# Dense mixture of an AdaLN/FFN stack: the third token tile's pair of rows summed, turned and given its logits later in the first tile

## The chip, the cores and the metric

One Trainium2 chip, one NeuronCore. The metric is the device time of one execution of the whole program in microseconds; 3 runs of the kernel before are shown by their median and range. TensorE is called PE below, VectorE DVE, ScalarE ACT, GpSimd POOL, and SyncE, which issues most of the transfers, SP.

## The reference, cut to what matters

The program is a stack of four layers on x of shape (8, 512, 256), 4096 tokens in all. Each layer adds to x the output of a "cond" part followed by an "ffn" part. The change lies in the ffn of the second layer, a dense mixture of 8 experts: all experts are computed for every token, and only their weights are sparse (the top 2 of 8).

```python
x_norm = x / jnp.maximum(jnp.linalg.norm(x, axis=-1, keepdims=True), eps)
logits = jnp.einsum('bsd,ed->bse', x_norm, c_norm) + jnp.einsum('bsd,ed->bse', x, w_route)
gates = _top_k_softmax(logits, TOP_K)                      # 2 of 8, else 0
h = jax.nn.gelu(jnp.einsum('bsd,edh->bseh', x, w1) + b1, approximate=False)
expert_out = jnp.einsum('bseh,ehd->bsed', h, w2) + b2      # 256 -> 128 -> 256 per expert
out = jnp.einsum('bse,bsed->bsd', gates, expert_out)
```

Its input x here is the output of the second layer's cond part: a shared expert plus 2 routed experts per token. The routed experts' weighted rows lie in DRAM in two halves (first choice, second choice) and are fetched, added in a pair, turned and added to the shared expert's output before the mixture can start on a tile.

## The kernel before, in words

Tokens are held with features on the partitions: `XT` (x) and `HT` (the mixture's input) are 128 partitions x 2 halves x 4096 tokens. The mixture runs over `NTILE` = 8 tiles of `TILE` = 512 tokens, and in each over the `E` = 8 experts. Every engine has its own program, written out in order by hand; nothing schedules them but semaphores.

For expert f of tile j:

- PE, `mixture_up(j, f)` (L2012): 2 matmuls of HT by the expert's up weights into bank f % 4 (each float32 matmul shows as 2 in the trace).
- ACT, `mixture_hidden(j, f)` (L751): GELU of that bank into `hid[f % 4]`.
- DVE, in `mixture_tile(j)` (L1441): `hid` times `g1`, the gate of that expert for each token, spread over all partitions. It is called the product f here.
- PE, the down-step (L2056): 2 matmuls of `hid` by the down weights, summed over the 8 experts in banks 4 and 5. It comes `LAG` = 2 steps behind the up-step. The sum in banks 4 and 5 is started by `bias_sum` (L2031): the biases of the experts (8 partitions) times the turned gates `g1T`.
- DVE (L1458): banks 4 and 5 added to `XT` at the end of the tile.

Beside it, two tiles ahead, the input of tile j + 2 is made:

- SP, `load_pair` (L458): the two halves of the pair's rows, 512 KB each, into `ypair` (in WB).
- DVE, `sum_pair` (L1272): the halves are added. PE, `turn_pair` (L1861): 8 transposes into banks 6 and 7. DVE, `add_turned` (L1278): these are added to HT; this lets `x_added` rise.
- ACT, `square` (L852): squares of HT for the norm. PE, `logits2` (L1985 and L1988): 4 matmuls into bank 7. ACT, `logits_copy` (L860). PE, `turn_logits` (L1997): 4 transposes into bank 6. DVE, `scores` (L1385).
- ACT, `norm_sqrt` (L864); DVE, `choose2` (L1389 to L1395, with L1171 to L1177 twice: 16 small operations that pick the top 2); ACT, `gate_exp` (L868); DVE, `gates` (L1399 to L1402).
- PE, `turn_gates` (L2003) into bank 6; ACT, `gates_copy` (L875); SP, `store_gates` (L486) to DRAM, then `load_gates` (L493 and L494): the same gates back, once to every partition (2 MB, `g1`) and once turned (16 KB, `g1T`). They raise `g_loaded`.

Tiles 0 and 1 have their inputs made before the loop, with the up-steps 0 to 3 of tile 0 in between. On SP the loads stand in the order gates of tile j, then pair of tile j + 2. On DVE, `mixture_tile(0)` begins with

```python
if ahead:
    sum_pair(1, j + 2)
dve.wait_ge(g_loaded[j % 2], j // 2 * 32 + 32)
```

so the first product of a tile stands behind the sum of the pair two tiles on. On PE, the loop of a tile places `turn_pair` of tile j + 2 at step 1, `logits2` at step 4 and `turn_logits` at step 6, and `turn_gates(j + 1)` at step 5 in tile 0 and at step 0 elsewhere. Tile 0's up-steps 0 to 3 are already done, so that in its steps 0 and 1 PE has only `turn_pair(2)`.

Of the kernel before, what the change touches and what calls it, by code (L numbers as in the profile page):

```python
# [38 lines left out]
NTILE = NTOK // TILE  # L39
# [24 lines left out]
def build_program(nc, t, out):  # L64
    ctx = ExitStack()
    with ctx:
# [3 lines left out]
        def sem(name):  # L70
            return ctx.enter_context(nc.semaphore(name))
# [220 lines left out]
        weighted, crow_psum, x_added = (sem(n) for n in ("weighted", "crow_psum", "x_added"))  # L292
# [380 lines left out]
        def _(act):  # L673
# [172 lines left out]
            def square(j):  # L846
                act.wait_ge(x_added, NTILE + j + 1)
                if j:

                    act.wait_ge(logit_psum, NBLK + NTILE + j)  # L850
                for k in range(KD):
                    i = nc.scalar.activation(sq[:, k], HT[:, k, cols(j)], ACT.Square)  # L852
                i.then_inc(sq_ready, 1)

            def logits_copy(j):
                act.wait_ge(logit_psum, NBLK + NTILE + j + 1)
                if j:

                    act.wait_ge(logit_turned, j)
                nc.scalar.copy(gate_logitT, banks[7][0:RL]).then_inc(logitT_ready, 1)  # L860
# [9 lines left out]
            def gates_copy(j):  # L870
                act.wait_ge(gT_psum, j + 1)
                if j >= 2:

                    act.wait_ge(gates_stored, 16 * (j - 1))
                nc.scalar.copy(gT[:, j % 2], banks[6][0:NSUB * E, 0:P]).then_inc(gT_ready, 1)  # L875

            def mixture_hidden(j, f):
                hidden(ffn[2], f % RING, j * E + f, ACT.Gelu, v1b[:, f:f + 1], "act_hid")
# [12 lines left out]
            for j in range(NTILE):  # L891
                for f in range(E):
                    if j or f >= RING:
                        mixture_hidden(j, f)
                    if f == (1 if j else 5) and j + 1 < NTILE:
                        gates_copy(j + 1)
                    if j + 2 < NTILE:
                        if f == 3:
                            square(j + 2)
                        if f == 5:  # L900
                            logits_copy(j + 2)
                        if f == 7:
                            norm_sqrt(j + 2)
                            gate_exp(j + 2)
# [91 lines left out]
        def _(dve):  # L996
# [390 lines left out]
            def choose2(j):  # L1387
                dve.wait_ge(gate_act, 2 * j + 1)
                link(V.tensor_scalar(q_z, q_n, 1e-12, None, ALU.max))  # L1389
                link(V.reciprocal(q_x, q_z))  # L1390
                link(V.tensor_tensor(q_tmp, g_raw[:, :, 0:E], wide(q_x), ALU.mult))
                link(V.tensor_tensor(q_log, q_tmp, g_raw[:, :, E:2 * E], ALU.add))
                top2(q_log, NSUB, q_m1, q_p1, q_mask1, q_m2, q_p2, q_mask2, q_eq, q_tmp, q_sel)
                link(V.tensor_tensor(q_mask1, q_log, wide(q_m2), ALU.is_ge))
                V.tensor_tensor(q_sel, q_log, wide(q_m1), ALU.subtract).then_inc(gate_step, 1)  # L1395
# [37 lines left out]
            def mixture_tile(j):  # L1433

                ahead = j + 2 < NTILE
                if ahead:
                    sum_pair(1, j + 2)
                dve.wait_ge(g_loaded[j % 2], j // 2 * 32 + 32)
                for f in range(E):
                    dve.wait_ge(S["act_hid"], j * E + f + 1)  # L1440
                    V.tensor_tensor(hid[:, f % RING], hid[:, f % RING], g1[:, j % 2, f], ALU.mult).then_inc(S["hid_ready"], 1)  # L1441
                    if j:
                        conv_tap(j - 1, f)
                    if j == 0 and f == RING - 1:
                        choose2(1)
                        gates(1)
                    if ahead:
                        if f == 2:
                            add_turned(1, j + 2)
                        if f == 6:  # L1450
                            scores(j + 2)
                        if f == 7:
                            choose2(j + 2)
                            gates(j + 2)
                dve.wait_ge(S["hid_used"], (j + 1) * E + RING)
                for m in range(KD):
                    x_t = XT[:, m, cols(j)]
                    ins = V.tensor_tensor(x_t, x_t, banks[4 + m][:], ALU.add)  # L1458
                ins.then_inc(S["out_free"], 1)
                dve.wait_ge(S["out_free"], j + 2)  # L1460
                dve.sem_inc(S["out_done"], 1)
# [73 lines left out]
            with dve.Fori(0, B // 2) as j2:  # L1535
                for i in range(2):
                    j = j2 * 2 + i
# [77 lines left out]
        def _(pe):  # L1615
# [383 lines left out]

            def turn_gates(j):  # L2000
                pe.wait_ge(gates_ready, j + 1)
                pe.wait_ge(x_added, NTILE + j + 1)
                nc.tensor.transpose(banks[6][0:NSUB * E, 0:P], g_w[:, j % 2].rearrange("p e s -> p (e s)"), ident[:]).then_inc(gT_psum, 1)  # L2003

            S = ffn[2]
# [20 lines left out]
            for j in range(NTILE):  # L2026

                def bias_sum():
                    pe.wait_ge(g_loaded[j % 2], j // 2 * 32 + 32)
                    for m in range(KD):  # L2030
                        nc.tensor.matmul(banks[4 + m][:], v2b[:, half_of(m)], g1T[:, j % 2], start=True, stop=False)  # L2031

                def gate_work(f):
                    if f == (0 if j else 5) and j + 1 < NTILE:
                        turn_gates(j + 1)
                    if f == 1 and j + 2 < NTILE:
                        turn_pair(1, j + 2)
                    if f == 4 and j + 2 < NTILE:
                        logits2(j + 2)
                    if f == 6 and j + 2 < NTILE:  # L2040
                        turn_logits(j + 2)

                for f in range(E + LAG):
                    if f < E:
                        if j or f >= RING:
                            mixture_up(j, f)
                        gate_work(f)
                    h = f - LAG
                    if h == 0:

                        pe.wait_ge(S["out_free"], j + 1)
                        bias_sum()
                    if h >= 0:
                        pe.wait_ge(S["hid_ready"], j * E + h + 1 + RING)
                        for m in range(KD):
                            last = nc.tensor.matmul(banks[4 + m][:], v2[:, h, half_of(m)], hid[:, h % RING],  # L2056
                                                    start=False, stop=h == E - 1)
                        last.then_inc(S["hid_used"], 1)
# [86 lines left out]
            with pe.Fori(0, B // 2) as j2:  # L2145
                for i in range(2):
                    j = j2 * 2 + i
# [104 lines left out]
```

## Time and profile before

| | us |
|---|---|
| median of 3 runs | 3025.03 (3024.31 to 3025.57) |
| the profiled execution, time | 3022.2 |
| its span | 3020.3 |
| PE busy | 2734.6 (91% of the span) |
| DVE busy | 1448.9 (48%) |
| ACT busy | 861.3 (29%) |
| the mixture's down-steps, L2056, first to last start | 2324.9 to 2596.3 |

The times of an instruction are from the start of the span. A number in square brackets at the end of a timeline's row is the idle time of that engine before it, with what ended it. The granted clock is a share of TensorE's full speed: 1.00 is 2.4 GHz, 0.50 is 1.2 GHz. The change touches only the first of the mixture's 8 tiles, about 2308 to 2355 us.

### The profile page before, as it was taken

What the parts mean: (1) busy time and instruction counts of PE and PEld (TensorE: products, weight loads), DVE (VectorE), ACT (ScalarE), POOL (GpSimd) and SP (SyncE); (2) the same over time, 40 slices, a digit from 0 to 9 for tenths busy, and PEclk for the clock granted to TensorE, in tenths of its full rate; (3) what the DMA queues carried; (4) which work ended last, traced back from release to release, by engine and by line L of the source; (5) the groups of instructions that cost most, each with busy time, mean ns of one, the idle gap of its engine ahead of it and who ended that gap; (6) DMA issues with size and microseconds to landing.
All of it is one profiled execution on the core that took longest, in us unless ns stands there. A gap on an engine that the chain in (4) does not pass through costs nothing.

```text
span 3020.3 us, 72228 instructions
## 1 busy us (share of the span) xinstructions
PE 2734.6 (91%) x27894; PEld 2099.7 (70%) x27894; DVE 1448.9 (48%) x7485; ACT 861.3 (29%) x2744; POOL 411.1 (14%) x481
## 2 busy tenths in 40 slices
PE   7998888889888888879999999799997999998787
PEld 5776777777777777768888888455783334486476
DVE  5665666566666665641111111466443566743622
ACT  2222222222222222222222222111452332433332
POOL 1001000000000000001111111222441000002233
PEclk9999999999999999999999999899998999999989
DMA  9992000000001000036656665421443421000123
GB/s 315 383 356 83 10 10 10 10 10 6 10 10 38 10 10 10 10 108 203 200 184 198 202 188 183 155 78 51 126 140 119 168 105 58 1 0 1 40 84 101
DMA packets 219801, 300.64 MB, mean 100 GB/s; under 512 B 58072, under 2 KB 161088, under 8 KB 218112
## 3 DMA queue, kind: packets, MB, share of 16 engines
q1 hardware_dynamic: 200256, 246.16, 24.7%
q0 software_dynamic: 17344, 48.78, 4.5%
q8 instruction: 190, 3.11, 0.4%
q10 hardware_dynamic: 1920, 1.84, 0.2%
q14 instruction: 91, 0.75, 0.1%
HBM read 169.69 MB, written 127.04 MB: 98 GB/s over the span
## 4 chain that ended last, share of the span: by engine, by line
PE 78%; DVE 8%; issue 5%; ACT 5%; DMA 2%; POOL 1%; another core or an unknown queue 0%; SPq 0%; POOLq 0%; DVEq 0%; ACTq 0%
PE bank L1659 20%; PE bank L1827 9%; PE bank L1839 9%; PE bank L1646 8%; ACT gate_r L718 3%; DVE rhpart L1133 3%; PE bank L1911 3%; PE bank L2012 3%; PE bank L2056 3%; PE bank L2128 2%; PE bank L1962 2%; PE bank L1973 2%; PE bank L2219 2%; PE bank L2231 2%; PE bank L2105 2%
## 5 line engine op out<-in xcount | busy, mean ns | idle before, releaser
L1659 PE MATMUL bank<-h_high,WB 128*128 128x8 f16 x9216 | 418.7, 169 | 64.2 <-issue 32.5
L1659 PEld LDWEIGHTS bank<-h_high,WB 128*128 128x128 f16 x9216 | 339.1, 105 | 170.0 <-DVE h_high L1149 78.2
L1659 PE MATMUL bank<-rhpart,WB 128*128 128x8 f16 x6144 | 287.7, 171 | 88.3 <-DVE rhpart L1133 88.2
L1659 PEld LDWEIGHTS bank<-rhpart,WB 128*128 128x128 f16 x6144 | 242.2, 106 | 133.8 <-DVE rhpart L1133 131.4
L1827 PE MATMUL bank<-WA,WB 128*128 128x256 f32 x1248 | 310.0, 381 | 5.3 <-DMA WA<-in_L_ffn_b 5.3
L1839 PE MATMUL bank<-WB,hid 128*128 128x256 f32 x1248 | 313.8, 379 | 0.0
L1659 PE MATMUL bank<-h_low,WB 128*128 128x8 f16 x4608 | 298.6, 171 | 0.2
L1646 PE MATMUL bank<-XT,WB 128*128 128x128 f32 x768 | 295.3, 481 | 0.0
L1827 PEld LDWEIGHTS bank<-WA,WB 128*128 128x128 f32 x1248 | 238.6, 191 | 38.6 <-issue 5.7
L767 ACT ACTIVATE hid<-bank,b_up 128x256 f32<-128x256 f32 x312 | 148.0, 474 | 395.3 <-PE bank L1827 394.0
L1839 PEld LDWEIGHTS bank<-WB,hid 128*128 128x128 f32 x1248 | 234.2, 190 | 30.3
L1227 DVE TENSOR_TENSOR y_dest<-WA,pad_row 128x2 uint32<-128x2 f32 x78 | 12.5, 161 | 484.1 <-PE bank L1814 484.1
L627 POOL DMA_INDIRECT expert_rows<-WA,y_dest x156 | 149.6, 959 | 589.9 <-DVE WA L1251 488.9
L718 ACT ACTIVATE gate_r<-bank 128x16 f32<-128x16 f32 x512 | 93.7, 183 | 467.9 <-PE bank L1659 463.8
L1659 PEld LDWEIGHTS bank<-h_low,WB 128*128 128x128 f16 x4608 | 212.5, 106 | 12.8
L1149 DVE TENSOR_TENSOR_SCAN h_high<-mix_times,mix_plus 128x32 f16<-128x32 f32 x512 | 115.0, 225 | 178.7 <-ACT mix_plus L722 177.2
L1646 PEld LDWEIGHTS bank<-XT,WB 128*128 128x128 f32 x768 | 192.7, 312 | 0.7
L722 ACT ACTIVATE mix_plus<-bank 128x16 f32<-128x16 f32 x512 | 94.7, 185 | 311.6 <-PE bank L1659 308.9
L603 POOL TENSOR_TENSOR hid<-GB,unscale 128x128 f32<-128x128 f32 x64 | 29.3, 458 | 1114.7 <-DVE GB L1150 678.8
L1133 DVE SCALAR_TENSOR_TENSOR rhpart<-gate_r,GB 128x16 f16<-128x16 f32 x384 | 67.4, 176 | 151.6 <-ACT gate_r L718 147.4
L2056 PE MATMUL bank<-hid,WA 128*128 128x512 f32 x256 | 122.1, 611 | 0.0
L2012 PE MATMUL bank<-HT,WA 128*128 128x512 f32 x256 | 119.7, 593 | 0.0
(361 smaller groups left out, 4176.1 us busy)
## 6 DMA issues: line engine op xcount, KB each, us to landing
WB<-in_L_ffn_w SPq DMA_DIRECT2D x78, 1024.0 KB, 7.2
tile_rows<-WA SPq DMA_DIRECT2D x32, 2176.0 KB, 20.9
WA<-tile_rows SPq DMA_DIRECT2D x78, 272.0 KB
GB<-gates SPq DMA_DIRECT2D x8, 2048.0 KB
WA<-expert_rows SPq DMA_DIRECT2D x16, 512.0 KB
WB<-expert_rows SPq DMA_DIRECT2D x16, 512.0 KB
WA<-in_L_ffn_b SPq DMA_DIRECT2D x40, 128.0 KB, 8.2
picked_out<-WA SPq DMA_DIRECT2D x2, 2048.0 KB
```

What stands on the lines that cost most here:

```text
L627: nc.gpsimd.indirect_dma_start(yg, bass.IndirectOffsetOnAxis(ap=y_dest[:, x, s:s + 1], axis=0), yrow[:, x % 2, s], None).then_inc(yrow_sto ...
L718: nc.scalar.activation(flat(gate_r), gate_in(r_bank, s), ACT.Tanh, scale=0.5 / GSCALE).then_inc(r_ready, 1)
L722: nc.scalar.activation(even(mix_plus[:]).rearrange("p (k b) -> p k b", k=KD), gate_in(c_bank, s), ACT.Tanh, scale=1.0 / GSCALE).then_inc(c ...
L767: nc.scalar.activation(hid0[:, f], banks[f % RING][:, 0:ET], ACT.Gelu, bias=b0_up[:, i, f:f + 1]).then_inc(S["hid_ready"], 1)
L1133: nc.vector.scalar_tensor_tensor(rhpart[:, 0], gate_r[:], 1.0, h, ALU.add, ALU.mult).then_inc(rh_part, 1)
L1149: nc.vector.tensor_tensor_scan(h_high[:], mix_times[:], mix_plus[:], 0.0, ALU.mult, ALU.add).then_inc(h_part, 1)
L1646: nc.tensor.matmul(gate_banks[g][:, m * W:(m + 1) * W], wx[:, g, k, m * P:(m + 1) * P], xview[:, k, bass.ds(it * STEPS, STEPS)], start=Fal ...
L1659: last = nc.tensor.matmul(bank[:, m * width + s * B:m * width + (s + 1) * B], wpart[:, g, w, k, m * P:(m + 1) * P], part[a][:, k * B:(k + ...
L1827: last = nc.tensor.matmul(banks[f % RING][:, 0:ET], w0_up[i][:, k, f * P:(f + 1) * P], xgT[:, i, k], start=k == 0, stop=k == KD - 1)
L1839: last = nc.tensor.matmul(banks[4 + m][:, 0:D], hid0[:, h, half_of(m)], w0_down[i][:, h], start=h == 0, stop=h == F0 - 1)
L2012: last = nc.tensor.matmul(banks[f % RING][:], v1[:, f, k], HT[:, k, cols(j)], start=k == 0, stop=k == KD - 1)
L2056: last = nc.tensor.matmul(banks[4 + m][:], v2[:, h, half_of(m)], hid[:, h % RING], start=False, stop=h == E - 1)
```

## The change

In tile 0 alone, the work on the pair of tile 2 is placed later in the order of three engines; the other tiles keep their order. On DVE, `sum_pair(1, 2)` moves from the front of the tile, before the wait for the gates, to behind product 3. `add_turned(2)` moves from behind product 2 to behind product 4, and `scores(2)` from behind product 6 to behind product 7. On PE, `turn_pair(2)` moves from step 1 to step 4, `logits2(2)` from step 4 to step 6, `turn_logits(2)` from step 6 to step 7. On ACT, `square(2)` moves from step 3 to step 5 and `logits_copy(2)` from step 5 to step 6. `turn_gates(1)`, which writes bank 6, now stands behind a `turn_pair(2)` that is not yet read out of it, and so waits for `x_added` of one tile more. No computation is added or left out.

```diff
@@ ACT
                     if j + 2 < NTILE:
-                        if f == 3:
+                        if f == (3 if j else 5):
                             square(j + 2)
-                        if f == 5:
+                        if f == (5 if j else 6):
                             logits_copy(j + 2)
                         if f == 7:
                             norm_sqrt(j + 2)
@@ DVE
                 ahead = j + 2 < NTILE
-                if ahead:
+                if ahead and j:
                     sum_pair(1, j + 2)
                 dve.wait_ge(g_loaded[j % 2], j // 2 * 32 + 32)
                 for f in range(E):
...
                     if j == 0 and f == RING - 1:
+                        sum_pair(1, 2)
                         choose2(1)
                         gates(1)
                     if ahead:
-                        if f == 2:
+                        if f == (2 if j else 4):
                             add_turned(1, j + 2)
-                        if f == 6:
+                        if f == (6 if j else 7):
                             scores(j + 2)
                         if f == 7:
                             choose2(j + 2)
@@ PE
             def turn_gates(j):
                 pe.wait_ge(gates_ready, j + 1)
-                pe.wait_ge(x_added, NTILE + j + 1)
+                pe.wait_ge(x_added, NTILE + j + (2 if j == 1 else 1))
...
                 def gate_work(f):
                     if f == (0 if j else 5) and j + 1 < NTILE:
                         turn_gates(j + 1)
-                    if f == 1 and j + 2 < NTILE:
+                    if f == (1 if j else 4) and j + 2 < NTILE:
                         turn_pair(1, j + 2)
-                    if f == 4 and j + 2 < NTILE:
+                    if f == (4 if j else 6) and j + 2 < NTILE:
                         logits2(j + 2)
-                    if f == 6 and j + 2 < NTILE:
+                    if f == (6 if j else 7) and j + 2 < NTILE:
                         turn_logits(j + 2)
```

The change adds one line to the file, so that PE's line numbers are higher by one in it. PE's order, before, from `turn_logits(1)` to the down-step behind `turn_gates(1)` (L1861 `turn_pair(2)`, L2031 `bias_sum`, L2056 down-steps, L2012 up-steps, L1985 and L1988 `logits2(2)`, L2003 `turn_gates(1)`):

```order
L1997 MATMUL bank<-ident,row_ops 128x17 x4
L1861 MATMUL bank<-ident,WB 128x128 x8
L2031 MATMUL bank<-g1T,v2b 128x512 x2
L2056 MATMUL bank<-hid,WA 128x512 x4
L2012 MATMUL bank<-HT,WA 128x512 x2
L1985 MATMUL bank<-HT,rw 17x512 x2
L1988 MATMUL bank<-WB,rsq 17x512 x2
L2056 MATMUL bank<-hid,WA 128x512 x2
L2012 MATMUL bank<-HT,WA 128x512 x2
L2003 MATMUL bank<-ident,g_w 32x128
L2056 MATMUL bank<-hid,WA 128x512 x2
```

The same stretch of PE in the changed kernel:

```order
L1998 MATMUL bank<-ident,row_ops 128x17 x4
L2032 MATMUL bank<-g1T,v2b 128x512 x2
L2057 MATMUL bank<-hid,WA 128x512 x4
L2013 MATMUL bank<-HT,WA 128x512 x2
L1862 MATMUL bank<-ident,WB 128x128 x8
L2057 MATMUL bank<-hid,WA 128x512 x2
L2013 MATMUL bank<-HT,WA 128x512 x2
L2004 MATMUL bank<-ident,g_w 32x128
L2057 MATMUL bank<-hid,WA 128x512 x2
L2013 MATMUL bank<-HT,WA 128x512 x2
L1986 MATMUL bank<-HT,rw 17x512 x2
L1989 MATMUL bank<-WB,rsq 17x512 x2
```

The 8 transposes of `turn_pair(2)` stood in front of the bias sum, and now stand behind it, two down-steps and an up-step; the 4 logit matmuls now stand behind `turn_gates(1)`.

DVE's order at the head of tile 0, as a difference (L1385 `scores(1)`, L1272 `sum_pair(2)`, L1441 the products, L1278 `add_turned(2)`, L1389 the first of `choose2(1)`):

```order
 L1278 TENSOR_TENSOR HT<-HT,bank 128x512 x2
 L1385 COPY g_raw<-bank 128x68
+L1441 TENSOR_TENSOR hid<-hid,GB 128x512 x4
 L1272 TENSOR_TENSOR WB<-WB 128x1024
-L1441 TENSOR_TENSOR hid<-hid,GB 128x512 x3
-L1278 TENSOR_TENSOR HT<-HT,bank 128x512 x2
-L1441 TENSOR_TENSOR hid<-hid,GB 128x512
 L1389 TENSOR_SCALAR q_all<-q_all 128x4
 L1390 RECIPROCAL q_all<-q_all 128x4
```

The pair's sum now stands behind four products instead of in front of them. Further on in the same tile, behind `gates(1)` (ends with L1402):

```order
 L1401 RECIPROCAL q_all<-q_all 128x4
 L1402 TENSOR_TENSOR g_w<-q_all 128x4x8
+L1441 TENSOR_TENSOR hid<-hid,GB 128x512
+L1278 TENSOR_TENSOR HT<-HT,bank 128x512 x2
 L1441 TENSOR_TENSOR hid<-hid,GB 128x512 x3
 L1385 COPY g_raw<-bank 128x68
-L1441 TENSOR_TENSOR hid<-hid,GB 128x512
 L1389 TENSOR_SCALAR q_all<-q_all 128x4
 L1390 RECIPROCAL q_all<-q_all 128x4
```

`add_turned(2)` now comes behind product 4, and `scores(2)` behind all of the tile's products.

## Rows read from the trace of the kernel before

**Rows 1.** The page, part 1 (busy time, share of the span, instructions).

```profile
PE 2734.6 (91%) x27894; PEld 2099.7 (70%) x27894; DVE 1448.9 (48%) x7485; ACT 861.3 (29%) x2744; POOL 411.1 (14%) x481
```

**Rows 2.** Timeline of PE, 2300 to 2395 us (start, us, engine, line, operation).

```profile
2313.89 0.42 PE L1997 MATMUL bank<-ident,row_ops 17*128 17x17 f32 x4 [0.67 <-ACT row_ops L860]
2319.32 1.97 PE L1861 MATMUL bank<-ident,WB 128*128 128x128 f32 x8 [5.01 <-DVE WB L1272]
2321.22 3.78 PE L2031 MATMUL bank<-g1T,v2b 8*128 8x512 f32 x4
2324.92 6.24 PE L2056 MATMUL bank<-hid,WA 128*128 128x512 f32 x8
2331.00 1.88 PE L2012 MATMUL bank<-HT,WA 128*128 128x512 f32 x4
...
2352.56 1.88 PE L2012 MATMUL bank<-HT,WA 128*128 128x512 f32 x4
2354.83 0.28 PE L2003 MATMUL bank<-ident,g_w 128*32 128x128 f32 x1 [0.39 <-DVE g_w L1402]
...
2357.80 1.07 PE L1861 MATMUL bank<-ident,WB 128*128 128x128 f32 x8 [0.96 <-DVE WB L1272]
2358.70 1.88 PE L2012 MATMUL bank<-HT,WA 128*128 128x512 f32 x4
```

**Rows 3.** Timeline of DVE, 2314 to 2395 us.

```profile
2318.04 1.23 DVE L1272 TENSOR_TENSOR WB<-WB 128x1024 f32<-128x1024 f32 x1 [3.47 <-DMA WB<-expert_rows]
2319.18 1.89 DVE L1441 TENSOR_TENSOR hid<-hid,GB 128x512 f32<-128x512 f32 x3
2321.32 1.28 DVE L1278 TENSOR_TENSOR HT<-HT,bank 128x512 f32<-128x512 f32 x2 [0.26 <-PE bank L1861]
...
2323.13 0.16 DVE L1389 TENSOR_SCALAR q_all<-q_all 128x4 f32<-128x4 f32 x1
```

**Rows 4.** Timeline of SP's queue, 2280 to 2640 us: issues of transfers.

```profile
2308.01 0.35 SPq L493 DMA_DIRECT2D GB<-gates  x1
2308.40 0.37 SPq L494 DMA_DIRECT2D g1T<-gates  x1
2308.81 1.14 SPq L458 DMA_DIRECT2D WB<-expert_rows  x2
```

**Rows 5.** DMA packets in 2309:2314, 2314.2:2314.3 and 2317.4:2317.5 us.

```profile
DMA packets 127, 2.08 MB, mean 416 GB/s; under 512 B 0, under 2 KB 0, under 8 KB 0
DMA packets 23, 0.02 MB, mean 205 GB/s; under 512 B 4, under 2 KB 22, under 8 KB 23
DMA packets 5, 0.00 MB, mean 21 GB/s; under 512 B 3, under 2 KB 5, under 8 KB 5
```

**Rows 6.** Windows: busy PE, PEld, DVE, ACT, POOL; then granted clock, DMA share, GB/s.

```profile
2316.00:2316.50 0.50, 0.00 (x0) 0.00 (x0) 0.00 (x0) 0.50 (x1) 0.00 (x0) 0.91 1.07 381
2330.00:2330.50 0.50, 0.50 (x2) 0.19 (x1) 0.00 (x0) 0.07 (x1) 0.00 (x0) 0.93 0.00 0
```

**Rows 7.** The clock's earlier rise: timeline (PE at 2293 us), then windows.

```profile
2293.12 3.27 PE L1985 MATMUL bank<-HT,rw 128*17 128x512 f32 x4 [1.38 <-DVE HT L1278]
2295.50:2296.00 0.50, 0.50 (x2) 0.15 (x1) 0.00 (x0) 0.00 (x0) 0.00 (x0) 0.57 1.11 348
```

**Rows 8.** A fall with PE busy: timeline of PE at 2636 us, then windows.

```profile
2636.38 2.73 PE L2099 MATMUL bank<-hid,WA 128*128 128x1 f32 x24
2638.98 14.06 PE L2105 MATMUL bank<-WA,GB 65*128 65x256 f32 x36
2640.00:2641.00 1.00, 1.00 (x6) 0.84 (x5) 0.97 (x2) 0.98 (x2) 0.00 (x0) 0.84 0.00 0
```

**Rows 9.** Timeline of ACT, 2314 to 2395 us.

```profile
2326.90 0.23 ACT L868 ACTIVATE q_all<-q_all 128x32 f32<-128x32 f32 x1 [10.25 <-DVE q_all L1395]
...
2328.79 1.28 ACT L751 ACT_TABLE_LOAD   x1 [0.61 <-PE bank L2056]
...
2347.61 0.69 ACT L751 ACTIVATE hid<-bank,v1b 128x512 f32<-128x512 f32 x1 [3.29 <-PE bank L2012]
```

## The prediction

> **What bounds the kernel now.** I read the page first, then the timeline of each engine around the head of the mixture, then the queue of SP and the packets, and last the granted clock in narrow windows. The page says that PE is busy for 91% of the span [rows 1], and in the mixture it is nearly never without work: the change can give time only where PE stands still, or where it runs slowly. One place has both. PE ends turn_logits(1) at 2314.31 and then has nothing for 5.01 us, until turn_pair(2) starts at 2319.32, released by DVE's sum of pair 2 [rows 2]. DVE had itself waited for that pair's transfer until 2318.04 [rows 3]. Behind the sum on DVE stand the products 0 to 3, and behind turn_pair(2) on PE stand the bias sum and the down-steps 0 and 1, none of which needs the pair.
>
> Do these have their own input earlier? They need the gates of tile 0 (g_loaded). SP issues the gates at 2308.01 and 2308.40 and the pair at 2308.81, on one queue [rows 4]. The gates go in packets of 8 KB and more, the pair in packets of 1 KB. From 2309 to 2314 all 127 packets are large ones and carry 2.08 MB, the size of the gates; the last packet of the 2 KB kind, which only g1T has, falls in 2314.2 to 2314.3, and the pair's last ones in 2317.4 to 2317.5 [rows 5]. So the two transfers follow each other and do not share. DVE started 0.6 us after the pair's last packets (2317.45 to 2318.04) [rows 3, 5]; with 0.6 to 0.8 us behind 2314.3 the gates are there at about 2315.05 (an estimate from these rows).
>
> The idle time has a second price. The granted clock falls in the window 2316.0 to 2316.5 (its mean is 0.91, so at about 2316.4) and rises in 2330.0 to 2330.5 (mean 0.93, at about 2330.05) [rows 6]. All that PE does from 2319.32 to 2330 is at half speed.
>
> **Prices at full clock.** From 2331.00 to 2352.56 PE runs without a gap: 12 groups of four matmuls (an up-step, a down-step, or half of the logits), a turn of logits of 0.42 and a turn of gates of 0.28 [rows 2]. (21.56 - 0.70) / 12 = 1.74 us a group. turn_pair is 0.90 us from its start at 2357.80 to the next start at 2358.70 [rows 2]. The bias sum is one group of four.
>
> **The change, part by part.**
>
> 1. The sum of pair 2 goes behind four products, turn_pair(2) behind the bias sum, two down-steps and an up-step. PE starts when the gates are there, at 2315.05 and not at 2319.32: **4.3 us less idle**. Product 0 takes 0.63 us (1.89 / 3, [rows 3]) beside the bias sum of 1.74 us, so down-step 0 does not wait. Four products end by about 2317.6, before the pair is there at 2318.04: the sum of the pair is as early as before. It is ready at about 2319.2, while PE at full clock reaches turn_pair(2) only at 2315.05 + 4 x 1.74 = 2322.0, so that wait is covered by 2.8 us.
>
> 2. The clock. Before, turn_pair(2), bias sum and down-steps 0 and 1 took from 2319.32 to 2331.00, 11.68 us; at full clock they are 0.90 + 3 x 1.74 = 6.12. The half rate cost 5.56 us. After the change PE is idle for only 0.7 us (2314.31 to 2315.05), but what it does then is light: the bias sum feeds the array with 8 partitions of 128. The kernel shows one fall of the clock without any idle time: in 2640 to 2641, with PE busy throughout, after 24 matmuls with one column and 1.7 us of matmuls with 65 partitions [rows 8]. And in tile 0 the bias sum at half clock, with PE busy, did not bring the rise; it came after 5.1 us of the down-steps, which use the whole array (2324.92 to 2330.05) [rows 2, 6]. I therefore take it that the clock falls at 2316.4 as before, while PE is at the bias sum. That sum then ends at 2317.2 (1.35 us of it at full rate, the last 0.41 at half). The rise comes after some whole-array work at half rate: 5.1 us by the row just named, 2.9 us by the earlier rise at about 2296.0, which followed logit matmuls begun at 2293.12 [rows 7]. These are my bounds; I take the middle, 4.0 us, since the two stand equally near. So half rate runs from 2316.4 to 2321.2, 4.8 us, and costs 2.4 us: **3.2 us less than before** (2.6 to 3.7 with the bounds).
>
>    The page "TensorE: Matmul & The Clock Gate" of the Trainium skill, in its section "HAM oscillation — how this bites in real kernels", puts the throttling down to idle gaps between bursts; by that rule a gap of 0.7 us leaves the clock up and nothing of the 5.56 us is paid. The fall in rows 8 speaks against reading it so strictly. What it would give is the first rival.
>
> 3. turn_gates(1) now waits for add_turned(2). Its chain starts at the pair's landing: sum 1.14 (2318.04 to 2319.18), choose2(1) 3.77 (2323.13 to 2326.90), exponential 0.23, the load of the GELU table 1.28, GELU 4 0.69, product 4 about 0.63, add_turned 1.28 [rows 3, 9]. That is 9.0 us, so x_added rises at about 2327.1. PE reaches turn_gates(1) at 2315.05 + 6 x 1.74 + 0.90 + 2.4 = 2328.8: no wait, with 1.7 us to spare. At full clock it would be there at 2326.4 and wait 0.7. Behind that wait stand on PE down-step 3, up-step 6 and the logits, on ACT gates_copy(1) and the squares, and on SP the gates of tile 1 and, behind them, pair 3; as turn_gates(1) itself comes much earlier than before, SP's transfers come earlier too.
>
> 4. The logits go two steps back, their turn one. From turn_gates(1) to turn_gates(2) PE now has 10 groups and both turns, 17.4 + 0.7 = 18.1 us. Only the end of that is tight: turn_gates(2) came 7.22 us after the start of GELU 7 (2347.61 to 2354.83) and with 0.39 us of waiting for DVE [rows 2, 9]. scores(2) is now behind product 7, but ACT loads a table of 1.28 us in the same time, which hides its copy. And turn_logits(2) adds 0.42 us of PE work behind up-step 7. So the wait goes to nothing: **0.4 us less**. If ACT's load did not cover the copy, it would be 0.2 us more.
>
> Everything else, the number of instructions and of bytes, is unchanged. From turn_gates(2) on the order is that of before.
>
> **The sum.** turn_gates(2) starts at 2328.8 + 18.1 = 2346.9, before at 2354.83: 4.3 + 3.2 + 0.4 = 7.9 us less. The profiled execution took 3022.2 us and would take 3014.3. The median of the runs is 3025.03, 2.8 us above it; the saving is the same in both, so the median should be 3017.1. 0.2% of the time is 6.05 us, about what a measurement of this kernel can tell from no change; by the bounds of the clock the saving is 7.3 to 8.4, and with a microsecond for clock steps later on (each rise can come somewhat earlier or later) the forecast's own range is 3015.5 to 3018.8.
>
> **The rivals.**
>
> - *The clock stays up.* For it: the gap is 0.7 us, and gaps of 1.38 us at half clock did not keep the clock from rising [rows 7]. Against it: rows 8 and the light work around the gap. It saves 4.3 + 5.56 + 0.4, less 0.7 of waiting at turn_gates(1): 9.6 us, 3015.4.
> - *The gates are no earlier than the pair*, because g_loaded is raised late. Then the change does not do what it says: PE starts at 2318.04, 1.3 us earlier, and cold. Half rate covers the bias sum (3.5 us) and 4.0 us more and costs 3.75, 1.8 less than before. With the 0.4 that is 3.5 us less, 3021.5. The packets speak against it.
> - *The gain is given back in tile 1.* DVE has its conv taps and pair 3 there, and PE waits 0.96 us for pair 3's sum [rows 2]. If that sum were held by its transfer, the saving would be lost: 3025. Against it: its load is brought forward.
> - *Slower: PE stuck behind turn_gates(1).* The new wait hangs on the pair's landing, by the chain of 9.0 us, and PE's queue is in order. Once the pair lands after 2327.7, that is 9.7 us later than it did, turn_gates(1) is later than 2336.7 and the change loses; each microsecond more costs one. A landing at 2335.5 would give 3033. Nothing in the rows delays the pair, as its issue is not moved.
>
> **How the numbers follow.** Forecast 0.60, clock stays up 0.20, gates late 0.10, given back 0.06, slower 0.04. Faster by over 0.2% are the forecast, but for 0.02 of it, and the first rival: 0.78. Within 0.2%: 0.02 + 0.10 + 0.06 = 0.18. Slower: 0.04. The range reaches from the first rival less a microsecond and a half, 3014.0, past the forecast's upper end to 3020.0, where a late rise of the clock and some microsecond of later clock steps come together; the last three cases, 0.20, lie outside.
>
> **What would show it.** The timeline of PE with the bias sum in front of turn_pair(2) and starting at 2315; DVE's first product at the same time, its sum of the pair still at about 2318; the granted clock down from about 2316.4 to between 2320 and 2322.5; no idle time before turn_gates(1); turn_gates(2) at about 2347, and from there the timeline of before moved by 8 us. The prediction is wrong if the bias sum starts at 2318, if PE waits over a microsecond at turn_gates(1), or if the clock is low for much longer than 5 us.

## The result and the profile after

| | before | after |
|---|---|---|
| median of 9 runs each, us | 3025.18 (3023.08 to 3029.19) | 3018.95 (3014.50 to 3022.11) |
| ratio, 95% interval | | 0.9977 (0.9968 to 0.9985) |
| the profiled execution, time and span | 3022.2, 3020.3 | 3018.72, 3016.9 |
| turn_logits(1) starts at | 2313.89 | 2319.24 |
| from there to turn_gates(2) | 40.94 | 32.75 |
| from turn_logits(1) to the span's end | 706.4 | 697.7 |

The change saves 6.2 us, 0.23%; the interval of the ratio makes that 4.5 to 9.7 us. The stretch it touches is 8.2 us shorter in the profile. The last line is the cleaner comparison of two traces, since it leaves out what happened before the change's place: 8.8 us, of which 0.6 lie behind turn_gates(2). The kernel before was profiled once; c3_change_again below repeats the comparison of the medians.

The timeline of PE of the changed kernel, to set beside [rows 2] (PE's lines are one higher: L1998 turn_logits, L2032 bias sum, L2057 down-steps, L2013 up-steps, L1862 turn_pair, L2004 turn_gates):

```profile
2319.24 0.41 PE L1998 MATMUL bank<-ident,row_ops 17*128 17x17 f32 x4 [0.67 <-ACT row_ops L860]
2320.72 1.95 PE L2032 MATMUL bank<-g1T,v2b 8*128 8x512 f32 x4 [1.06 <-DMA g1T<-gates]
2322.60 5.40 PE L2057 MATMUL bank<-hid,WA 128*128 128x512 f32 x8
2327.84 1.88 PE L2013 MATMUL bank<-HT,WA 128*128 128x512 f32 x4
2329.55 1.04 PE L1862 MATMUL bank<-ident,WB 128*128 128x128 f32 x8
...
2333.86 0.27 PE L2004 MATMUL bank<-ident,g_w 128*32 128x128 f32 x1
...
2350.27 1.88 PE L2013 MATMUL bank<-HT,WA 128*128 128x512 f32 x4
2351.99 0.29 PE L2004 MATMUL bank<-ident,g_w 128*32 128x128 f32 x1
...
2354.96 1.07 PE L1862 MATMUL bank<-ident,WB 128*128 128x128 f32 x8 [0.96 <-DVE WB L1272]
```

The wait of 5.01 us for DVE's sum has become one of 1.06 us for the gates. turn_pair(2) comes at 2329.55 without a wait, turn_gates(1) and turn_gates(2) come without one, and the wait of 0.96 us at turn_pair(3) is the one of before to the hundredth.

DVE of the changed kernel, beside [rows 3]:

```profile
2320.67 2.50 DVE L1441 TENSOR_TENSOR hid<-hid,GB 128x512 f32<-128x512 f32 x4 [0.74 <-DMA g1T<-gates]
2323.52 1.22 DVE L1272 TENSOR_TENSOR WB<-WB 128x1024 f32<-128x1024 f32 x1 [0.35 <-DMA WB<-expert_rows]
...
2331.30 1.28 DVE L1278 TENSOR_TENSOR HT<-HT,bank 128x512 f32<-128x512 f32 x2
```

Four products fit in front of the pair's landing with 0.35 us to spare, and the sum starts 4.3 us behind the start of turn_logits(1); before it was 4.15. add_turned(2) ends at 2332.6, 1.3 us before PE reaches turn_gates(1).

The clock of the changed kernel, in windows as in [rows 6]:

```profile
2323.00:2323.50 0.50, 0.50 (x2) 0.26 (x1) 0.17 (x1) 0.00 (x0) 0.00 (x0) 0.71 0.00 0
2326.50:2327.00 0.50, 0.50 (x3) 0.26 (x2) 0.43 (x3) 0.00 (x0) 0.00 (x0) 0.88 0.00 0
```

It falls at 2323.2, with PE at down-step 0, and is back at 2326.6. In what follows, the time at half rate is summed up from such windows of 0.5 us (twice the part of full speed that is missing): 3.4 us here, 13.7 us before (2316.4 to 2330.05, of which PE worked 10.7).

### The profile page after: what moved, and what is told of

Its sections match the earlier page's. It is cut to its first block, busy times and chain, and to the rows that moved or that the text cites. A ratio compares the mean times of both kernels' runs of the same rounds, so it can differ in the third digit from the quotient of the medians.

```text
span 3016.9 us, 72227 instructions
## 1 busy us (share of the span) xinstructions
PE 2732.5 (91%) x27894; PEld 2098.6 (70%) x27894; DVE 1448.4 (48%) x7485; ACT 861.8 (29%) x2744; POOL 411.6 (14%) x481
## 4 chain that ended last, share of the span: by engine, by line
PE 79%; DVE 8%; issue 5%; ACT 5%; DMA 2%; POOL 1%; another core or an unknown queue 0%; SPq 0%; ACTq 0%; POOLq 0%; DVEq 0%
PE bank L1660 20%; PE bank L1828 9%; PE bank L1840 9%; PE bank L1647 8%; ACT gate_r L718 3%; DVE rhpart L1133 3%; PE bank L1912 3%; PE bank L2013 3%; PE bank L2057 3%; PE bank L2129 2%; PE bank L1963 2%; PE bank L1974 2%; PE bank L2220 2%; PE bank L2232 2%; PE bank L2106 2%
## 5 line engine op out<-in xcount | busy, mean ns | idle before, releaser
L2057 PE MATMUL bank<-hid,WA 128*128 128x512 f32 x256 | 121.3, 608 | 0.0
L2013 PE MATMUL bank<-HT,WA 128*128 128x512 f32 x256 | 119.7, 593 | 0.0
```

The source lines that it names most:

```text
L2013: last = nc.tensor.matmul(banks[f % RING][:], v1[:, f, k], HT[:, k, cols(j)], start=k == 0, stop=k == KD - 1)
```

## The experiments

Eleven runs followed: ten other kernels, and the changed kernel once more (c3_change_again). "Head" is the time from the start of turn_logits(1) to that of turn_gates(2) in the kernel's profile; "to the end" is from turn_logits(1) to the end of the span; both are told as the difference to before (40.94 and 706.4 us), as is the median, which is compared with the runs of before on the same chip. In the profiles of the kernels turn_logits(1) itself starts anywhere from 2313.9 to 2320.4, so a median carries a scatter that the head does not have.

| kernel | median, us | saved by the median | ratio, interval | head | saved in the head | saved to the end | half rate, us |
|---|---|---|---|---|---|---|---|
| the change | 3018.95 | 6.2 | 0.9977 (0.9968 to 0.9985) | 32.75 | 8.2 | 8.8 | 3.4 |
| a1_dve_only | 3026.72 | 0.6 | 0.9998 (0.9989 to 1.0007) | 40.07 | 0.9 | 1.4 | 10.2 |
| a2_pe_only | 3022.20 | 5.1 | 0.9982 (0.9973 to 0.9991) | 35.97 | 5.0 | 5.2 | 6.8 |
| a3_before_warm | 3021.08 | 6.3 | 0.9980 (0.9971 to 0.9989) | 35.73 | 5.2 | 5.1 | 0 |
| a4_after_warm | 3017.18 | 10.2 | 0.9967 (0.9955 to 0.9979) | 31.86 | 9.1 | 8.9 | 0 |
| b1_up3 | 3018.26 | 8.0 | 0.9973 (0.9963 to 0.9984) | 31.87 | 9.1 | 7.5 | 6.8, before the head |
| b2_early_pair | 3018.16 | 8.1 | 0.9976 (0.9967 to 0.9985) | 32.79 | 8.2 | 6.2 | 3.4 |
| b3_gates_late | 3023.10 | 3.2 | 0.9990 (0.9981 to 0.9999) | 37.83 | 3.1 | 3.2 | 10.2 |
| b4_early_load_only | 3021.60 | 4.7 | 0.9986 (0.9977 to 0.9995) | 35.51 | 5.4 | 5.4 | 6.8 |
| c1_bias_later | 3013.79 | 10.2 | 0.9969 (0.9956 to 0.9981) | 31.91 | 9.0 | 8.7 | 0 |
| c2_early_pair_bias_later | 3014.03 | 9.9 | 0.9967 (0.9955 to 0.9979) | 32.01 | 8.9 | 8.9 | 0 |
| c3_change_again | 3015.86 | 8.1 | 0.9973 (0.9961 to 0.9984) | 32.80 | 8.1 | 8.8 | 3.4 |

The medians of before were 3025.18, then 3027.33 (a), 3026.25 (b) and 3023.95 (c).

### Which engine's order held the work

a1_dve_only, DVE's order alone:

```diff
-                if ahead:
+                if ahead and j:
                     sum_pair(1, j + 2)
...
                     if j == 0 and f == RING - 1:
+                        sum_pair(1, 2)
+                        add_turned(1, 2)
                         choose2(1)
...
-                        if f == 2:
+                        if f == 2 and j:
                             add_turned(1, j + 2)
```

> The kernel before with DVE's order alone changed: the sum of pair 2 behind product 3 and add_turned(2) right behind it; PE and ACT in the order of before. Theory (PE's in-order queue holds the bias sum and the down-steps behind turn_pair(2)): PE stays idle for about 5 us and starts turn_pair(2) where it did, since four products end before the pair lands; 0 to 0.5 us saved, 3025. Rival (DVE's order is what held the work): the bias sum starts some 4 us earlier and 6 to 8 us are saved, 3018.

a2_pe_only, the order of PE and ACT, with only the sum of the pair back in its old place on DVE (add_turned(2) and scores(2) keep their later places there):

```diff
-                if ahead and j:
+                if ahead:
                     sum_pair(1, j + 2)
...
                     if j == 0 and f == RING - 1:
-                        sum_pair(1, 2)
                         choose2(1)
```

(against the changed kernel)

> The changed kernel with the sum of pair 2 back in front of the products on DVE; PE and ACT in the new order. Theory: the bias sum starts when the gates are there, then PE waits about 3 us for product 0, which is behind the sum; down-step 0 starts 1.8 us after the sum's start, 5 us earlier than before, with the clock low for 4 us of down-steps. 5.3 us saved by the prediction's prices, 3020, so 2.6 us short of the change as forecast. Rival (DVE's order is what held the work): nothing saved, 3025.

PE of a1_dve_only (its lines are two higher than before's):

```profile
2318.98 0.41 PE L1999 MATMUL bank<-ident,row_ops 17*128 17x17 f32 x4 [0.67 <-ACT row_ops L860]
2324.38 1.97 PE L1863 MATMUL bank<-ident,WB 128*128 128x128 f32 x8 [4.98 <-DVE WB L1272]
2326.28 3.77 PE L2033 MATMUL bank<-g1T,v2b 8*128 8x512 f32 x4
```

PE of a2_pe_only:

```profile
2319.22 0.42 PE L1997 MATMUL bank<-ident,row_ops 17*128 17x17 f32 x4 [0.67 <-ACT row_ops L860]
2320.42 1.95 PE L2031 MATMUL bank<-g1T,v2b 8*128 8x512 f32 x4 [0.79 <-DMA g1T<-gates]
2325.23 5.97 PE L2056 MATMUL bank<-hid,WA 128*128 128x512 f32 x8 [2.86 <-DVE hid L1441]
```

With DVE's order alone PE has its wait of before, 4.98 us, although the products are ready: they are behind a matmul in PE's queue that needs the pair. The 0.9 us in its head are the clock and not the order: it fell at 2323.2, 4.2 us behind the start of turn_logits(1) (2.5 before), and rose at 2333.4, so that PE worked 9.0 us at half rate instead of 10.7. By the median nothing is clear of the scatter (0.9989 to 1.0007). With PE's order alone the bias sum starts early but down-step 0 waits 2.86 us for the product, which stands behind the sum on DVE; 5.0 us saved where 5.3 were expected. So the order of PE and ACT, with the late add_turned(2) and scores(2), is worth 5.0 us, and DVE's order shows no gain by itself; the place of the sum on DVE is worth 3.2 us on top of PE's.

### The clock's part

a3_before_warm and a4_after_warm have matmuls whose result nobody reads, in the wait; `5` of them in the kernel before, `2` in the changed one:

```diff
             turn_logits(1)
+            for _ in range(5):
+                nc.tensor.matmul(banks[4][:], v1[:, 0, 0], HT[:, 0, cols(0)], start=True, stop=True)
             for j in range(NTILE):
```

> The kernel before with five 512-column whole-array float32 matmuls, whose result nobody reads, put on PE between turn_logits(1) and turn_pair(2), 4.4 us in a wait of 5.0 us. Theory (half of the gap's price is the clock): the granted clock stays up from 2314 to 2331, turn_pair(2) starts where it did and turn_pair(2) to down-step 1 take 6.1 us instead of 11.7: 5.6 us saved, 3019.5. Rival (the light bias sum lets the clock fall in spite of them): under 3 us saved, a half rate begins during the bias sum. If only the idle time counted, 0 saved.

> The changed kernel with two such matmuls (1.74 us) in its short wait in front of the bias sum. Theory: the clock stays up; the bias sum starts 0.7 to 1.0 us later, the half rate's cost of 1.7 to 2.4 us goes, and up to 0.7 us of waiting at turn_gates(1) comes: 0 to 1 us faster than the changed kernel. Rival (the clock falls in spite of them): 0.7 to 1.0 us slower than the changed kernel, with a low clock in the down-steps.

PE of a3_before_warm (L2027 the added matmuls):

```profile
2318.99 0.42 PE L1997 MATMUL bank<-ident,row_ops 17*128 17x17 f32 x4 [0.67 <-ACT row_ops L860]
2319.34 4.56 PE L2027 MATMUL bank<-HT,WA 128*128 128x512 f32 x10
2324.42 1.09 PE L1861 MATMUL bank<-ident,WB 128*128 128x128 f32 x8 [0.53 <-DVE WB L1272]
2325.45 1.98 PE L2033 MATMUL bank<-g1T,v2b 8*128 8x512 f32 x4
2327.35 3.70 PE L2058 MATMUL bank<-hid,WA 128*128 128x512 f32 x8
```

turn_pair(2) starts 5.43 us behind turn_logits(1), exactly where it did before. But the transposes take 1.09 us and not 1.97, the bias sum 1.98 and not 3.78, the two down-steps 3.70 and not 6.24, and the head is 5.2 us shorter (5.6 expected). This prices the half rate with the wait left in place: the clock behind the wait had cost 5.2 us, about as much as the 5.01 us of idle time itself. In a4_after_warm the clock stays up too, the bias sum starts 0.8 us later than in the changed kernel (2.27 us behind turn_logits(1) against 1.48), and the head is 0.9 us shorter, at the upper end of the 0 to 1 us expected.

### A real up-step in the gap

b1_up3, against the changed kernel:

```diff
-            for f in range(1, RING):
+            for f in range(1, RING - 1):
                 mixture_up(0, f)
             turn_gates(0)
...
             turn_logits(1)
+            mixture_up(0, RING - 1)
```

(and on ACT its GELU behind `logits_copy(1)`)

> The changed kernel with a real up-step in the place of the idle matmuls of a4_after_warm: up-step 3 of tile 0 goes from in front of turn_gates(0) to behind turn_logits(1), its GELU to behind logits_copy(1). PE then waits about 1.8 us more in front of turn_gates(0), which the gates' chain sets anyway. Theory: as a4_after_warm, the clock stays up through the bias sum and the down-steps; 1 to 2 us faster than the changed kernel, 9 to 10 us faster than before. Rival (the clock falls at the head all the same): like the changed kernel or up to 1 us slower, 6 to 8 us faster than before.

```profile
2304.83 3.70 PE L2014 MATMUL bank<-HT,WA 128*128 128x512 f32 x8
2310.41 0.28 PE L2005 MATMUL bank<-ident,g_w 128*32 128x128 f32 x1 [1.89 <-DVE g_w L1403]
2311.09 1.18 PE L1863 MATMUL bank<-ident,WB 128*128 128x128 f32 x8 [0.39 <-issue]
2313.65 3.60 PE L1987 MATMUL bank<-HT,rw 128*17 128x512 f32 x4 [1.38 <-DVE HT L1279]
2317.04 2.72 PE L1990 MATMUL bank<-WB,rsq 128*17 128x512 f32 x4
2320.43 0.42 PE L1999 MATMUL bank<-ident,row_ops 17*128 17x17 f32 x4 [0.67 <-ACT row_ops L860]
2320.78 1.98 PE L2014 MATMUL bank<-HT,WA 128*128 128x512 f32 x4
2322.69 1.98 PE L2034 MATMUL bank<-g1T,v2b 8*128 8x512 f32 x4
```

The head behaves as in a4_after_warm, 31.87 us. But the up-step is missing where it stood: PE now waits 1.89 us in front of turn_gates(0) and again for 0.39 us in front of turn_pair(1), and the clock falls in that turn_pair(1), at about 2311.9, for 6.8 us:

```profile
2311.50:2312.00 0.50, 0.50 (x6) 0.41 (x4) 0.00 (x0) 0.50 (x1) 0.00 (x0) 0.90 0.09 22
```

No matmul with 8 partitions stands there; in the other kernels, which wait 0.15 to 0.18 us in front of turn_gates(0), there is no fall at this place. The logits then take 3.60 us where they took 1.89, and turn_gates(0) to turn_logits(1) takes 10.02 us against 7.95 in the changed kernel. My expectation took the first wait as free because the gates' chain ended it anyway; it had left out the clock. Expected were 1 to 2 us over the changed kernel; the head gives 0.9 and the median, 8.0 us saved against 6.2 and 8.1 for the change, shows no gain.

### The transfers

b4_early_load_only loads pair 2 as soon as its buffer is free, in front of tile 0's gates on SP, with every other engine in the order of before:

```diff
+            sp.wait_ge(crow_psum, NTILE + 1)
+            load_pair(1, 2)
             for j in range(NTILE):
                 store_gates(j)
                 load_gates(j)
-                if j + 2 < NTILE:
+                if j and j + 2 < NTILE:
                     sp.wait_ge(crow_psum, NTILE + j + 1)
```

b2_early_pair also moves the sum of pair 2 in front of `scores(1)` on DVE, and so out of the head of the tile. b3_gates_late is the changed kernel with `load_gates(0)` behind `load_pair(1, 2)`.

> The kernel before with pair 2 loaded early as in b2_early_pair and nothing else: every engine's order but SP's as before, the sum of the pair still behind scores(1) and in front of the products. Theory: the sum runs 0.3 us after turn_logits(1), turn_pair(2) starts at 1.5 us instead of 5.0, the bias sum at 2.4 us: 3.5 us of idle time less, and 2 to 3.5 us of half rate less, 5.5 to 7 us saved. Rival (the order on DVE and PE was the cost, not the transfer): 0 to 1 us saved.

> The kernel before, PE and ACT in its order, but pair 2 loaded as soon as turn_pair(0) has freed its buffer, some 15 us earlier and in front of the gates on SP, and its sum on DVE in front of scores(1). Theory (only the pair's landing held PE): turn_pair(2) runs some 0.4 us after turn_logits(1), inside the wait for the gates, and the bias sum follows at 1.3 us. As fast as the change or up to 1 us faster if the clock falls as there, so 7 to 9 us faster than before; 2 us more if 0.9 us of transposes keep the clock up. Rival (the transfers of the gates are what counts, or the early pair delays them): the bias sum starts later than 2 us after turn_logits(1), and under 5 us are saved.

> The changed kernel with pair 2 issued in front of tile 0's gates on SP. It prices the landing of the gates, the third case of the prediction. Theory: the bias sum starts when the pair and the gates have both landed, 2.5 to 3 us later than in the changed kernel, on a clock that has fallen: 3 to 5 us slower than the changed kernel, 3 to 5 us faster than before. Rival (the two transfers share the engines and the order on SP does not matter): within 1 us of the changed kernel.

PE of b4_early_load_only:

```profile
2318.53 0.41 PE L1999 MATMUL bank<-ident,row_ops 17*128 17x17 f32 x4 [0.67 <-ACT row_ops L862]
2320.39 1.09 PE L1863 MATMUL bank<-ident,WB 128*128 128x128 f32 x8 [1.45 <-DVE WB L1274]
2321.42 2.76 PE L2033 MATMUL bank<-g1T,v2b 8*128 8x512 f32 x4
2324.11 6.27 PE L2058 MATMUL bank<-hid,WA 128*128 128x512 f32 x8
```

PE of b2_early_pair:

```profile
2315.51 0.41 PE L2000 MATMUL bank<-ident,row_ops 17*128 17x17 f32 x4 [0.67 <-ACT row_ops L862]
2316.34 1.07 PE L1864 MATMUL bank<-ident,WB 128*128 128x128 f32 x8 [0.41 <-DVE g_raw L1387]
2317.34 1.98 PE L2034 MATMUL bank<-g1T,v2b 8*128 8x512 f32 x4
2319.24 5.40 PE L2059 MATMUL bank<-hid,WA 128*128 128x512 f32 x8
```

PE of b3_gates_late:

```profile
2313.97 0.41 PE L2001 MATMUL bank<-ident,row_ops 17*128 17x17 f32 x4 [0.66 <-ACT row_ops L863]
2317.73 3.75 PE L2035 MATMUL bank<-g1T,v2b 8*128 8x512 f32 x4 [3.34 <-DMA g1T<-gates]
2321.40 6.40 PE L2060 MATMUL bank<-hid,WA 128*128 128x512 f32 x8
```

Loading the pair early, with no other edit, saves 5.4 us of the head (5.5 to 7 expected): the wait was set by the pair's landing, and either an earlier landing or the new order shortens it. With the sum moved as well, the head is as short as the change makes it, 32.79 us, without a step of the gate work moved later; the gap of 5.01 us is 0.41 us. (Its profile gives less to the end of the span, 6.2 us; the stretch behind turn_gates(2) is 667.4 us there, 667.0 in b1_up3 and 664.9 to 665.8 in all others.) b3_gates_late shows that the order on SP decides when the gates land: the bias sum starts 3.76 us behind turn_logits(1) instead of 1.48, for one pair of 1 MB in front of them, although SP issues the gates 5.9 us ahead of turn_logits(1) in both. The later start (2.3 us) and 6.8 us more at half rate cost 5.1 us against the changed kernel in the head; by the medians, from different comparisons, 3.0 us of the saving are lost (4.9 by c3_change_again). Expected were 3 to 5 us.

### The bias sum behind the gap

c1_bias_later, against the changed kernel (c2_early_pair_bias_later has the same edit on b2_early_pair):

```diff
-                        nc.tensor.matmul(banks[4 + m][:], v2b[:, half_of(m)], g1T[:, j % 2], start=True, stop=False)
+                        nc.tensor.matmul(banks[4 + m][:], v2b[:, half_of(m)], g1T[:, j % 2], start=j > 0, stop=False)
...
                         pe.wait_ge(S["out_free"], j + 1)
+                    if h == (0 if j else 2):
                         bias_sum()
...
-                                                    start=False, stop=h == E - 1)
+                                                    start=j == 0 and h == 0, stop=h == E - 1)
```

> The changed kernel with tile 0's bias sum moved from in front of down-step 0 to in front of down-step 2; down-step 0 then starts the sum in banks 4 and 5. Theory (the light bias sum right behind the gap is what brings the clock down): PE waits 0.6 us longer, for product 0, and the whole-array down-steps follow at once; the clock stays up, 1.7 us of half rate less: about 1 us faster than the changed kernel. Rival (the gap alone brings it down): the clock falls in the down-steps and the kernel is 0.6 to 2 us slower than the changed kernel.

> Both: pair 2 loaded and summed early, PE and ACT in the order of before, and tile 0's bias sum behind down-step 1. Theory: turn_pair(2) fills the wait for the gates, the clock stays up; from the start of turn_logits(1) to that of turn_gates(2) 31.0 to 31.6 us, against 32.8 in the changed kernel and 40.9 before: 9 to 10 us faster than before and 1 to 2 us faster than the changed kernel. Rival (clock falls): as b2_early_pair or up to 1 us slower, 7 to 8 us faster than before.

> The changed kernel itself once more, beside the two others on the same chip, for its distance to them and to the kernel before. By the traces (40.94 us before and 32.75 after between turn_logits(1) and turn_gates(2)) it saves 8.2 us; by the first comparison's medians 6.2. Theory: the stretch's saving is the whole effect, the rest of the difference is the scatter of the runs, so 7 to 9 us. Rival (something behind the mixture gives 2 us back): 6 us again.

PE of c1_bias_later:

```profile
2314.83 0.42 PE L1998 MATMUL bank<-ident,row_ops 17*128 17x17 f32 x4 [0.67 <-ACT row_ops L860]
2316.97 3.67 PE L2058 MATMUL bank<-hid,WA 128*128 128x512 f32 x8 [1.72 <-DVE hid L1441]
2320.48 1.88 PE L2013 MATMUL bank<-HT,WA 128*128 128x512 f32 x4
2322.20 1.04 PE L1862 MATMUL bank<-ident,WB 128*128 128x128 f32 x8
2323.16 1.98 PE L2032 MATMUL bank<-g1T,v2b 8*128 8x512 f32 x4
```

PE of c2_early_pair_bias_later:

```profile
2318.68 0.41 PE L2000 MATMUL bank<-ident,row_ops 17*128 17x17 f32 x4 [0.67 <-ACT row_ops L862]
2319.50 1.06 PE L1864 MATMUL bank<-ident,WB 128*128 128x128 f32 x8 [0.41 <-DVE g_raw L1387]
2320.62 3.67 PE L2060 MATMUL bank<-hid,WA 128*128 128x512 f32 x8
...
2328.49 1.89 PE L1991 MATMUL bank<-WB,rsq 128*17 128x512 f32 x4 [0.66 <-ACT WB L854]
```

PE waits longer than in the changed kernel, 1.72 us against 1.06, and yet the clock stays up and down-steps 0 and 1 take 3.67 us instead of 5.40. The two kernels with the early pair say the same with the gap held equal: 0.41 us of idle and the transposes in both; with the bias sum behind them the clock falls (5.40 us for the down-steps), with the down-steps behind them it does not (3.67 us). In these profiles it is what PE does behind a short gap that goes with a fall, and not the gap's length alone. With the bias sum behind the gap, at once or behind the transposes, the clock fell while PE was at the bias sum or at down-step 0 (the change twice, b2_early_pair, b4_early_load_only); with 128-partition matmuls of 512 columns in the gap, right behind it or right behind the transposes, it stayed up (a3_before_warm, a4_after_warm, b1_up3, c1_bias_later, c2_early_pair_bias_later). The light matmuls are not needed for a fall, though: in b1_up3 one came earlier, behind waits of 1.89 and 0.39 us without them. All but the changed kernel are one profile each, and the moment of the fall differs for the same work, 2.5 us behind turn_logits(1) before and 4.2 in a1_dve_only; how far this chance plays in stays open.

c3_change_again saves 8.1 us by its median and 8.1 us in its head: nothing is given back behind the mixture, and the 6.2 us of the first comparison lie within the scatter of the medians. c1_bias_later is the quickest by its median, 3013.79, 2.1 us below the change beside it and 10.2 us below before. The two intervals overlap (0.9956 to 0.9981 and 0.9961 to 0.9984), so that its 0.9 us of head are shown by the traces and not by the medians. c2_early_pair_bias_later is equal to it, with a head of 32.01 us where 31.0 to 31.6 were expected: it avoids the change's delay of the gate work, but PE waits 0.66 us for the squares of the logits.

## Why the prediction was right

The forecast was 3017.1 us, 7.9 us less than before, in a range of 3014.0 to 3020.0. Measured were 3018.95 and 6.2 us less; 8.1 us less in the second comparison.

1. *The idle time.* Forecast: the bias sum 1.16 us behind the start of turn_logits(1), 4.3 us less idle. Measured: 1.48 us, and 5.01 - 1.06 = 3.95 us less. The bias sum came 0.3 us later than I had read from the packets; it is 1.20 us in a2_pe_only and 1.53 in c3_change_again, with the gates' load issued as before, so that this is within what differs from run to run. The order of the landings held, and so did the cover: the pair's sum was 4.3 us behind turn_logits(1), and the four products were done 0.35 us before it. a1_dve_only and a2_pe_only show that, with the transfers as they are, it takes PE's order, and that DVE's adds to it.

2. *The clock.* Forecast: a fall during the bias sum, 4.8 us at half rate, 2.4 us lost, 3.2 us less than before. Measured: a fall in down-step 0, 3.4 us at half rate. From the start of the bias sum to turn_gates(1) PE needs 13.14 us (2320.72 to 2333.86), at full clock 6 x 1.74 + 0.90 = 11.34: 1.8 us lost, 3.8 less than before. That the clock would fall though the gap is short was right, and a4_after_warm, c1_bias_later and the pair of b2_early_pair and c2_early_pair_bias_later speak for its reason, the light work. The rule in the Trainium skill's page "TensorE: Matmul & The Clock Gate" (section "HAM oscillation — how this bites in real kernels") would have given a saving of 9.6 us; the trace does not agree with it here: the clock fell at 2323.2, behind a gap of 1.06 us. The moment of the fall was wrong: taken over from before, it was to come 2.5 us behind turn_logits(1), and it came 4.0 us behind it. The rise was a guess between two rows, of which the one for 2.9 us is not whole-array work: its logit matmuls use 17 of the 128 columns. PE did 3.4 us of down-steps at half rate before the rise in the change and in a1_dve_only, 4.6 in a2_pe_only and 5.1 before, so that no fixed amount of work goes with it. That the size of this term came within 0.6 us is in part luck.

3. *turn_gates(1).* No wait, as forecast; add_turned(2) had ended 1.3 us earlier (1.7 forecast). ACT's part of the chain is what I had added up:

```profile
2328.43 0.23 ACT L868 ACTIVATE q_all<-q_all 128x32 f32<-128x32 f32 x1 [6.42 <-DVE q_all L1395]
2328.68 1.28 ACT L751 ACT_TABLE_LOAD   x1
2329.97 0.69 ACT L751 ACTIVATE hid<-bank,v1b 128x512 f32<-128x512 f32 x1
```

4. *turn_gates(2).* 18.13 us behind turn_gates(1) (18.1 forecast), and without its wait of 0.39 us.

3.95 + 3.8 + 0.4 = 8.15 us, and the head is 8.2 us shorter. The terms erred by 0.35 and 0.6 us with opposite signs, so that the sum is nearer than either; that too is luck.

Of the rivals, "the clock stays up" did not come about by the change itself; a4_after_warm is what it would have looked like, 0.9 us better. "The gates are no earlier than the pair" was priced by b3_gates_late at 3.1 us of head and 3.2 us of median, where the prediction had said 3.5. "Given back in tile 1": nothing, the wait of 0.96 us at turn_pair(3) is unchanged. "Stuck behind turn_gates(1)": no wait there in any of the kernels' profiles.

The 1.85 us between 3017.1 and 3018.95 are scatter, as far as the runs tell. In the two profiles compared first, the changed kernel came to turn_logits(1) 5.35 us later than before, over work that the change does not touch. 2.15 us of that were there at the end of the recurrence, 1316.59 before and 1318.74 after:

```profile
1316.59 1.02 PE L1669 MATMUL bank<-rw,hid 128*128 128x8 f32 x4 [0.27 <-ACT entry L735]
```

```profile
1318.74 1.02 PE L1670 MATMUL bank<-rw,hid 128*128 128x8 f32 x4 [0.27 <-ACT entry L735]
```

(the kernel before, then the changed one). Another 1.3 us came between turn_pair(0) and turn_logits(1) (24.11 us before, 25.43 after), in a stretch of low clock that had begun ahead of turn_pair(0) and lasted 13.7 us in the one and 17.1 us in the other. What made the remaining 1.9 us was not looked for.

## What to carry to other kernels

Where an engine's in-order queue has a wait on a transfer at its head, list what stands behind it on every engine that shares the wait, and move the independent part in front on all of them: on one alone it can be worth nothing. Price such a gap with the clock behind it, which was about half of its cost here (5.2 us beside 5.01), and try the work that uses all partitions directly behind a short gap, the light matmuls later (0.9 us of the head in c1_bias_later). And look first at whether the transfer could simply be issued earlier: two lines more on the DMA-issuing engine gave two thirds of this change, and with one more move all of it.

## What was not expected of the hardware

- A short idle time of 1.06 us, or even 0.41 us, was followed by a fall of the granted clock to 0.50 when matmuls with 8 partitions came right behind it or behind 1.07 us of transposes, and one of 1.72 us was not, when 128-partition down-steps did.
- The clock's low stretches behind the same work differ from execution to execution: 13.7 or 10.2 us around the same wait of PE and the same work behind it (before and a1_dve_only), and 13.7 or 17.1 us ahead of the mixture. 3.4 us more at half rate are 1.7 us of time for a busy PE, which can be a part of the 6 to 8 us between the fastest and the slowest of nine runs; how large a part was not measured.
